# A Mamba-like mixer on one core: a skip term seeded by ScalarE, a product summed by accumulating transfers, a mean square moved

## The chip, the cores and the metric

The kernel runs on one core of a Trainium2 chip. The metric is the device time of the whole program in microseconds. Five engines work side by side, each through its own instructions in order: TensorE (PE in the profile, PEld for its weight loads), VectorE (DVE), ScalarE (ACT), GpSimd (POOL) and SyncE (SP), which here only issues DMAs. They meet at semaphores. TensorE writes into the banks of PSUM. A difference of under about 0.5% can't be told from no change here.

## The reference

Input x has 8 sequences of 1024 tokens and 256 channels. The result is x plus an attention-like block plus a feed-forward block, both fed by the layer norm of x. The feed-forward block picks one of 8 experts for each token. The block at issue here is the mixer:

```
zxbcdt = xn @ in_proj_w.T                 # z (512), xBC (640), dt (8 heads)
xBC = silu(causal conv of 4 taps(xBC))    # x_ssm (512), B (64), C (64)
theta = clip(theta_base + lora(xn));  lambda = lambda_base + eta * theta^2
log_z = complex(-lambda * dt, theta * dt) # decay and turn of the state
state recurrence over time, complex, 8 heads x 64 x 32
y = Re(C . state) + x_ssm * D             # D: one number for each head
g = y * silu(z)
g = g * rsqrt(mean(g * g) + 1e-5) * norm_w
out = g @ out_proj_w.T
```

The kernel turns the recurrence into matmuls over chunks of tokens. B and C are multiplied by waves (exponentials times sines). Of C there are two forms: `cin` is C times the decaying wave, and "own C" (`cown`) is B times `cin`, token by token, with complex arithmetic: the real part is b_re times cin_re less b_im times cin_im, the imaginary part b_re times cin_im plus b_im times cin_re.

## The kernel before

Before about 290 us of the span lie the layer norm, the router, the experts and the projections that all tokens share. Nothing there is touched. Then comes the mixer. It walks over 32 macros (`MACROS`) of 256 tokens (`MT`), each of two chunks of 128 tokens (`TPM` = 2, `ch` = 0 or 1). 4 macros make a sequence.

Each engine has a function of its own (`sync_mixer`, `tensor_mixer`, `scalar_mixer`, `vector_mixer`, `gpsimd_mixer`) with small steps, and at its end one loop `for m in range(-BEFORE, MACROS)` that lists the steps in the order in which that engine runs them. `BEFORE` is 3. A step named `front_...` works ahead on macro m+1, m+2 or m+3, a step named `back_...` finishes macro m or starts m+1; the decorator `macro` drops steps whose macro does not exist. So the lists are the schedule: the program has nothing else that orders the work but the semaphore waits inside of the steps.

The steps of one macro, in the order in which data flows:

- SP `load_xn` loads the normed tokens of a macro into one of two buffers `xn_in`. PE `front_x_a`, `front_x_b`, `front_x_c` (L810) project them onto the 5 tiles of xBC in `bank_a`, `bank_b`, `bank_a`; ACT steps of the same names copy them out. PE `front_theta` and ACT `front_lambda` give theta and lambda. PE `front_z_a`, `front_z_b` and ACT `front_z` give the gate.
- DVE `front_conv` does the 15 remaining taps (L1145, ten in one step and five in another), `front_clip` clips theta and multiplies it by dt (L1153, L1156), `front_phase` and `front_decay` are scans, `front_frac` takes whole turns off. ACT `front_trig` and `front_exp` follow, and DVE `front_waves` (L1190, L1193, L1197) multiplies them.
- ACT `front_silu` (L1029) writes `xbc`, of which there is one buffer. SP `bounce` writes B and C to DRAM, `replicate` reads them back onto all rows (`rep`).
- DVE `front_cin` (L1203 to L1208) and `front_cown` (L1213 to L1218) form the two products of C; ACT `front_bpart` and DVE `front_bup` that of B. SP `stack_grow`, `stack_cin`, `stack_bup`, `stack_cown` then restack each result by four DMAs from SBUF to SBUF.
- ACT `front_skip` (L1037) writes D times x for a whole macro into one of two SBUF buffers `x_skip`. It is four activations of 256 columns.
- PE `front_turn` and `back_turn` transpose x and B in `bank_t`; ACT `front_tok` and `back_b` copy them out. PE `back_scores` (L891, L895) waits for all four stacks, DVE `back_mask` (L1231) masks the scores, PE `back_update` (L908), DVE `back_state` (L1239) and POOL `back_state` (L1302) carry the state on.
- PE `back_y` builds y of one chunk in `bank_y`. Its first matmul multiplies `x_skip` by the identity (L917, 512 columns); 8 and 8 further ones (L922, L926) add to it. DVE `back_gate` (L1249) multiplies y by the gate into `g`.
- ACT `back_square` squares `g`. PE `back_out` (L935) and `back_square_sum` (L943) write `bank_o`. DVE `back_ms` (L1256) turns the sum of squares into the mean plus eps, POOL `back_rms` takes it to the power -1/2, and DVE `back_final` (L1264) scales the output and adds `plus_tile`, which holds x plus the scaled expert row. SP `store` writes it out.
- POOL `back_gather` gathers the expert rows, ACT `back_scale` scales them, POOL `back_add_x` adds x by a DMA that accumulates.

A projection counts as two matmul instructions for each of its float32 products, so `front_x_a` shows as 8 and `back_y` as 2, 16 and 16.

## Time and profile before

| what | value |
|---|---|
| median of 3 runs | 1214.87 us (1214.17 to 1218.6) |
| profiled execution | 1216.32 us |
| its span | 1213.3 us |
| mean granted clock of TensorE in it | 0.944 |
| busy share of the span: PE, DVE, ACT, POOL | 87%, 84%, 69%, 28% |
| chain that ended last: DVE, PE, issue | 44%, 15%, 13% |

The span goes from the first to the last instruction; the rest of the profiled execution's time, 3.0 us, lies around it. A busy share over the whole span mixes the first 290 us with the mixer, so the views of the mixer alone are the ones to read. In a timeline the duration of an instruction or group overlaps the next one's start a little, as the engines are pipelined. What one costs its engine is the time from its start to the start of the next.

### The profile page before, as it was taken

How to read it: one execution, taken by the hardware profiler on the slowest of the kernel's cores; microseconds unless marked ns; L12 is line 12 of the kernel's file. 1: busy time of each engine (PE TensorE's matmuls, PEld its weight loads, DVE VectorE, ACT ScalarE, POOL GpSimd, SP SyncE). 2: the span in 40 equal slices, each digit the busy share in tenths (PEclk: the TensorE clock that was granted, in tenths of full speed). 3: DMA queues.
4: the chain of work that ended last, by engine and by line, in shares of the span. 5: the costliest groups of instructions: out<-in, count | busy, mean ns of one | idle time of the engine just before them, and what ended most of it. 6: DMA issues, size and time to landing. Idle time of an engine off the chain costs nothing.

```text
span 1213.3 us, 26160 instructions
## 1 busy us (share of the span) xinstructions
PE 1058.6 (87%) x8826; PEld 827.8 (68%) x8827; DVE 1019.1 (84%) x1870; ACT 834.9 (69%) x1517; POOL 334.1 (28%) x371
## 2 busy tenths in 40 slices
PE   4772288864799999999999999999999999999886
PEld 2341265543587888787887787877788778878675
DVE  5657922224999999999999999999999999999952
ACT  2441211114988888888888888888888888888750
POOL 2112666620122222223223222222222322222220
PEclk9895589997799999999999999999999999999987
DMA  7993145552445545454555544444554555454440
GB/s 229 356 374 130 36 139 164 155 123 70 130 137 152 158 146 151 146 155 148 158 143 154 156 153 145 152 151 150 154 156 145 151 157 153 144 156 146 129 147 15
DMA packets 144270, 185.53 MB, mean 153 GB/s; under 512 B 20143, under 2 KB 101344, under 8 KB 143761
## 3 DMA queue, kind: packets, MB, share of 16 engines
q1 hardware_dynamic: 113520, 138.31, 34.0%
q0 software_dynamic: 15744, 26.23, 10.7%
q10 hardware_dynamic: 14880, 19.40, 4.7%
q8 instruction: 69, 1.13, 0.4%
q14 instruction: 57, 0.46, 0.1%
HBM read 75.99 MB, written 40.63 MB: 96 GB/s over the span
## 4 chain that ended last, share of the span: by engine, by line
DVE 44%; PE 15%; issue 13%; DMA 2%; ACT 1%; SPq 1%; DVEq 1%; POOL 0%; POOLq 0%; ACTq 0%
DVE conv L1145 11%; PE ps L810 5%; DVE att L1231 3%; DVE g L1249 2%; DVE decay L1178 2%; DVE prod L1204 2%; DVE prod L1203 2%; DVE prod L1214 2%; DVE prod L1213 2%; DVE o_tile L1264 2%; DVE phase L1170 2%; PE ps L935 2%; DVE cown L1218 1%; DVE state L1239 1%; DVE lam L1162 1%
## 5 line engine op out<-in xcount | busy, mean ns | idle before, releaser
L810 PE MATMUL ps<-xn_in,win 128*128 128x256 f32 x1152 | 289.5, 393 | 25.4 <-DMA xn_in<-xnT_d 16.4
L810 PEld LDWEIGHTS ps<-xn_in,win 128*128 128x128 f32 x1152 | 214.0, 195 | 56.3 <-issue 14.5
L1145 DVE SCALAR_TENSOR_TENSOR conv<-x_pre,col,conv 128x256 f32<-128x256 f32 x480 | 195.1, 476 | 16.2 <-ACT conv L977 16.2
L1302 POOL TENSOR_TENSOR state_in<-state,cin_s 128x256 f32<-128x256 f32 x56 | 45.0, 803 | 386.9 <-DVE state L1239 386.9
L935 PE MATMUL ps<-wout,g 128*128 128x256 f32 x512 | 126.7, 392 | 3.9 <-DVE o_tile L1264 3.3
L935 PEld LDWEIGHTS ps<-wout,g 128*128 128x128 f32 x512 | 96.9, 195 | 20.0 <-issue 6.1
L1321 POOL TENSOR_TENSOR rms<-ms,cst 128x1 f32<-128x1 f32 x64 | 46.8, 732 | 221.2 <-DVE ms L1256 221.2
L631 DVE TENSOR_TENSOR r_tiles<-ps,r_expw 128x256 f32<-128x256 f32 x72 | 30.6, 425 | 90.0 <-issue 51.6
L534 PE MATMUL ps<-r_expw,r_tiles 128*128 x288 | 79.7, 420 | 11.6 <-issue 11.3
L922 PEld LDWEIGHTS ps<-att,x_tok 128*64 128x64 f32 x1024 | 54.6, 136 | 49.6 <-issue 34.9
L561 ACT ACTIVATE r_tiles<-ps 128x1024 f32<-128x1024 f32 x18 | 18.4, 1023 | 99.6 <-remote 60.9
L977 ACT ACTIVATE conv<-ps,col 128x256 f32<-128x256 f32 x160 | 83.6, 571 | 0.0
L1231 DVE TENSOR_TENSOR att<-ps,cst 128x1024 f32<-128x1024 f32 x64 | 77.1, 1205 | 5.8 <-PE ps L895 5.8
L1094 ACT ACTIVATE b_tok<-ps 128x512 f32<-128x512 f32 x64 | 37.6, 587 | 61.6 <-PE ps L879 61.6
L516 POOL DMA_INDIRECT r_tiles<-xn_d,e_tokens x72 | 69.1, 960 | 31.3 <-issue 19.7
L534 PEld LDWEIGHTS ps<-r_expw,r_tiles 128*128 128x128 f32 x288 | 54.3, 204 | 33.4 <-issue 27.2
L891 PE MATMUL ps<-cown_s,grow_s 64*128 64x128 f32 x1024 | 74.8, 286 | 1.7 <-DMA cown_s<-cown 1.5
L1037 ACT ACTIVATE x_skip<-xbc,col 128x256 f32<-128x256 f32 x128 | 54.6, 499 | 28.5 <-PE ps L926 28.5
L1308 POOL DMA_INDIRECT plus_tile<-expert_d,slot_of x64 | 69.1, 1079 | 18.4 <-issue 15.2
L1314 POOL DMA_DIRECT2D plus_tile<-x x64 | 61.4, 1123 | 39.8 <-ACT plus_tile L1101 39.7
L922 PE MATMUL ps<-att,x_tok 128*64 128x128 f32 x1024 | 70.0, 279 | 1.0 <-DVE att L1231 1.0
L943 PEld LDWEIGHTS ps<-cst,gsq 128*128 128x128 f32 x512 | 65.8, 194 | 7.4 <-issue 5.5
(170 smaller groups left out, 2390.2 us busy)
## 6 DMA issues: line engine op xcount, KB each, us to landing
cin_s<-cin SPq DMA_DIRECT2D x128, 129.0 KB, 2.3
rep<-bc_d SPq DMA_DIRECT2D x128, 128.0 KB
grow_s<-grow SPq DMA_DIRECT2D x128, 128.0 KB, 2.1
bup_s<-bup SPq DMA_DIRECT2D x128, 128.0 KB, 2.1
cown_s<-cown SPq DMA_DIRECT2D x128, 128.0 KB, 2.9
expert_d<-r_tiles ACTq DMA_DIRECT2D x18, 512.0 KB
xn_d<-r_tokens SPq DMA_DIRECT2D x16, 512.0 KB, 8.6
xnT_d<-r_tiles ACTq DMA_DIRECT2D x16, 512.0 KB, 7.2
```

What stands on the lines that cost most here:

```text
L516: pool.indirect_dma_start(e_in[b][:, t, :], None, xn_d, bass.IndirectOffsetOnAxis(ap=e_tokens[b][:, t:t + 1], axis=0)).then_inc(e_loaded[b ...
L534: last = nc.tensor.matmul(e_Y[b][:, t // 2, (t % 2) * D_MODEL:(t % 2 + 1) * D_MODEL], e_xT[b][:, kt, t * P:(t + 1) * P], w8[:, bass.ds(e + ...
L810: last = nc.tensor.matmul(dst, win[:, kt, n * P:(n + 1) * P], xn_in[b][:, kt, :], start=(kt == 0), stop=(kt == KT - 1))
L891: nc.tensor.matmul(bank_s[:, e, q * P:(q + 1) * P], grow_s[b][both(e), place(q), here], cown_s[b][both(e), place(q), here], start=True, st ...
L922: nc.tensor.matmul(bank_y[both(e), q * P:(q + 1) * P], x_tok[b][:, ch, own], att[ch][:, e * PAIRS + q, :], start=False, stop=False, skip_g ...
L935: nc.tensor.matmul(bank_o[:, 0:D_MODEL], g[ch][:, q, :], wout[:, q, :], start=(q == 0), stop=(q == PAIRS - 1))
L943: last = nc.tensor.matmul(bank_o[:, D_MODEL:D_MODEL + 1], gsq[:, q, :], k("ones")[:, 0:1], start=(q == 0), stop=(q == PAIRS - 1))
L977: last = nc.scalar.activation(conv[:, ct, :], src[:, d, :], ACT.Identity, bias=c("conv_b", ct), scale=c("conv_w", ct * D_CONV + D_CONV - 1))
L1145: nc.vector.scalar_tensor_tensor(conv[:, ct, :], x_pre[b][:, ct, tap:tap + MT], c("conv_w", ct * D_CONV + tap), conv[:, ct, :], ALU.mult, ...
L1231: nc.vector.tensor_tensor(att[ch][:, :, :], bank_s[:, :, :].rearrange("p e (h t) -> p (e h) t", h=4), k("causal")[:, None, :].broadcast_to ...
L1308: pool.indirect_dma_start(plus_tile[m % 2][ch][:, :], None, expert_d, bass.IndirectOffsetOnAxis(ap=slot_of[:, t:t + 1], axis=0)).then_inc( ...
L1314: pool.dma_start(plus_tile[m % 2][ch][:, :], x[t * P:(t + 1) * P, :], accum_op=ALU.add).then_inc(x_loaded[ch], 16)
```

## The change

Four things are edited, and the order of all five engines' loops is written anew.

- **The skip term.** `front_skip` and `x_skip` go. A new ACT step `back_seed` writes D times x of one chunk straight into `bank_y`, by four activations of 128 columns each. It waits until the chunk before was gated. `back_y` loses its matmul with the identity and begins with a wait for the seed. One matmul ahead of the loop (`opened`) writes the bank once. As the seed reads `xbc` later than `front_skip` did, `xbc` now has three buffers.
- **Own C.** DVE `front_cown` multiplies by b_re into `own[0]` (1024 columns) and by b_im into `own[1]` in two instructions of 512 columns, the first also times -1. The subtraction and addition go. SP `stack_cown` stacks `own[0]` alone, and a new POOL step `add_cown` adds `own[1]` onto it by four accumulating DMAs once that stack has landed. `back_scores` waits for `cown_added`.
- **The mean square** moves from DVE to ACT (`back_ms`).
- **The loops.** All five lists are reordered.

```
-                    sp.wait_ge(s["cown"], 2 * (m + 1))
-                    stack(cown_s[b], cown, MT, cown_landed[b])
+                    sp.wait_ge(s["cown"], 3 * m + 1)
+                    stack(cown_s[b], own[0], MT, cown_landed[b])
...
-                    for landed in (grow_landed, cin_landed, bup_landed, cown_landed):
+                    for landed in (grow_landed, cin_landed, bup_landed, cown_added):
...
-                    pe.wait_ge(s["xd"], m + 1)
-                    after(pe, s["gated"], t)
-                    nc.tensor.matmul(bank_y, ident, x_skip[b][:, :, here], start=True, stop=False, skip_group_check=True)
+                    pe.wait_ge(s["xd"], t + 1)
...
+                def back_seed(m, ch):
+                    t = m * TPM + ch
                     act.wait_ge(s["silu"], m + 1)
+                    act.wait_ge(s["opened"], 1)
+                    after(act, s["gated"], t)
                     for q in range(PAIRS):
+                        last = nc.scalar.activation(bank_y[:, q * P:(q + 1) * P], xbc[m % XBC_BUFS][:, q, ch * P:(ch + 1) * P], ACT.Copy, scale=c("D", q))
                     last.then_inc(s["xd"], 1)
...
+                    nc.scalar.activation(ms[ch][:, :], bank_o[:, D_MODEL:D_MODEL + 1], ACT.Identity, bias=k("eps"), scale=1.0 / D_INNER).then_inc(s["meansq"], 1)
...
+                    nc.vector.tensor_tensor(own[0][:, :, :, :], b_re, cin[:, :, :, 0:MT], ALU.mult).then_inc(s["cown"], 1)
+                    after(dve, cown_added[(m + 1) % 2], STACK * ((m + 1) // 2))
+                    b_im_one = rep[:, 1:2, :].broadcast_to([P, GROUPS2, MT])
+                    nc.vector.scalar_tensor_tensor(own[1][:, 0, :, :], b_im_one, -1.0, cin[:, 1, :, 0:MT], ALU.mult, ALU.mult).then_inc(s["cown"], 1)
+                    nc.vector.tensor_tensor(own[1][:, 1, :, :], b_im_one, cin[:, 0, :, 0:MT], ALU.mult).then_inc(s["cown"], 1)
...
+                def add_cown(m):
+                    b = m % 2
+                    pool.wait_ge(s["cown"], 3 * (m + 1))
+                    pool.wait_ge(cown_landed[b], STACK * (m // 2 + 1))
+                    for half in range(2):
+                        for part in range(2):
+                            pool.dma_start(cown_s[b][part::2, half * GROUPS2:(half + 1) * GROUPS2, :], own[1][half::2, part, :, :], accum_op=ALU.add).then_inc(cown_added[b], 16)
```

The new lists of iteration m, each in order. The second number is the chunk; z_a and z_b are `front_z_a` and `front_z_b`.

- SP: load_xn(m+3), stack_grow(m+1), load_hidden(m+3), load_dt(m+3), stack_cown(m+1), stack_cin(m+1), store(m,0), bounce(m+2), stack_bup(m+1), replicate(m+2), store(m,1). Before: load_xn, stack_grow, load_hidden, load_dt, stack_cin, stack_bup, stack_cown, bounce, store(m,0), replicate, store(m,1).
- PE: x_a(m+3), out(m,0), x_b(m+3), square_sum(m,0), turn(m+1,0), x_c(m+3), update(m,1), y(m,1), turn(m+1,1), theta(m+3), out(m,1), z_a(m+2), square_sum(m,1), back_turn(m+1,0), scores(m+1,0), z_b(m+2), y(m+1,0), back_turn(m+1,1), update(m+1,0), scores(m+1,1).
- ACT: seed(m,1), x_a(m+3), ms(m,0), scale(m,1), x_b(m+3), round(m+2), tok(m+1,0), x_c(m+3), halo(m+3), trig(m+2), square(m,1), exp(m+2), tok(m+1,1), seed(m+1,0), ms(m,1), z(m+2,0), bpart(m+2,0), back_b(m+1,0), silu(m+3), z(m+2,1), bpart(m+2,1), lambda(m+3), back_b(m+1,1), scale(m+1,0), square(m+1,0).
- DVE: final(m,0), frac(m+2), state(m,1), gate(m,1), conv(m+3) taps 0 to 9, clip(m+3), waves(m+2), mask(m+1,0), conv(m+3) taps 10 to 14, final(m,1), cin(m+2), gate(m+1,0), cown(m+2), mask(m+1,1), state(m+1,0), bup(m+2), lamdt(m+3), phase(m+3), decay(m+3). Before: waves(m+1), lamdt(m+2), cin(m+1), gate(m,0), conv(m+2) taps 10 to 14, state(m,0), mask(m,1), decay(m+2), bup(m+1), cown(m+1), ms(m,0), gate(m,1), frac(m+2), final(m,0), conv(m+3) taps 0 to 9, clip(m+3), state(m,1), ms(m,1), phase(m+3), mask(m+1,0), final(m,1).
- POOL: add_x(m,0), gather(m+1,1), state(m,0), gather(m+1,0), rms(m,0), add_cown(m+1), state(m,1), add_x(m,1), rms(m,1).

## Rows read from the trace of the kernel before

**Rows 1.** Busy time by engine from 450 to 1150 us: us (xcount), clock, DMA share, GB/s.
```profile
450.00:1150.00 700.00, 691.12 (x6404) 556.84 (x6400) 697.34 (x1169) 609.81 (x1143) 179.04 (x201) 1.00 0.50 150
```

**Rows 2.** The timeline of VectorE: start us, us, engine, line, operation, count.
```profile
802.31 1.19 DVE L1231 TENSOR_TENSOR att<-ps,cst 128x1024 f32<-128x1024 f32 x1
803.43 0.47 DVE L1264 SCALAR_TENSOR_TENSOR o_tile<-ps,rms,plus_tile 128x256 f32<-128x256 f32 x1
803.82 0.67 DVE L1190 TENSOR_TENSOR epos<-epos,dt_in 128x512 f32<-128x512 f32 x1
...
806.69 0.68 DVE L1162 TENSOR_TENSOR lam<-lam,dt_in 128x512 f32<-128x512 f32 x1
...
817.29 1.22 DVE L1213 TENSOR_TENSOR prod<-rep,cin 128x1024 f32<-128x1024 f32 x1
...
820.95 0.68 DVE L1249 TENSOR_TENSOR g<-ps,z_gate 128x512 f32<-128x512 f32 x1
821.55 0.68 DVE L1183 SCALAR_TENSOR_TENSOR frac<-frac,phase 128x512 f32<-128x512 f32 x1
...
822.54 4.04 DVE L1145 SCALAR_TENSOR_TENSOR conv<-x_pre,col,conv 128x256 f32<-128x256 f32 x10
826.50 0.68 DVE L1153 TENSOR_SCALAR theta<-ps 128x512 f32<-128x512 f32 x1
...
827.83 0.41 DVE L1239 TENSOR_TENSOR state<-ps,state_in 128x256 f32<-128x256 f32 x1
```

**Rows 3.** The timeline of TensorE in the same stretch.
```profile
811.71 0.63 PE L867 MATMUL ps<-cst,xbc 128*128 128x128 f32 x4
812.17 1.89 PE L810 MATMUL ps<-xn_in,win 128*128 128x256 f32 x8
813.90 1.89 PE L935 MATMUL ps<-wout,g 128*128 128x256 f32 x8
815.63 1.02 PE L917 MATMUL ps<-x_skip,cst 128*128 128x512 f32 x2
816.58 1.09 PE L922 MATMUL ps<-att,x_tok 128*64 128x128 f32 x16
...
818.62 1.05 PE L943 MATMUL ps<-cst,gsq 128*128 128x1 f32 x8
819.54 1.11 PE L810 MATMUL ps<-xn_in,win 128*128 128x256 f32 x4
...
821.19 1.13 PE L842 MATMUL ps<-hidden,wl2s 49*128 49x256 f32 x4
```

**Rows 4.** The timeline of ScalarE in the same stretch.
```profile
818.80 1.71 ACT L1037 ACTIVATE x_skip<-xbc,col 128x256 f32<-128x256 f32 x4 [0.97 <-PE ps L926]
...
824.66 0.20 ACT L1073 ACTIVATE cin<-decay 128x8 f32<-128x8 f32 x1
```

**Rows 5.** The timeline of SyncE's DMA issues in the same stretch.
```profile
803.92 0.34 SPq L789 DMA_DIRECT2D out<-o_tile  x1
804.31 0.59 SPq L713 DMA_DIRECT2D xn_in<-xnT_d  x1
```

**Rows 6.** Tile xn_in, 450 to 1150 us: its loads and their landing times.
```profile
L713 SPq DMA_DIRECT2D xn_in<-xnT_d x24: 585/586/597, 474.0 to 1107.0; - x24
...
DMA to landing us min/median/max: 4.0/4.2/6.1
```

**Rows 7.** The timeline of GpSimd, 800 to 828.5 us.
```profile
821.65 1.92 POOL L1314 DMA_DIRECT2D plus_tile<-x  x2
```

**Rows 8.** Tile plus_tile in the same stretch: its DMAs' landing times.
```profile
DMA to landing us min/median/max: 3.7/3.7/3.7
```

**Rows 9.** The timeline of TensorE late in the span.
```profile
1179.23 0.66 PE L879 MATMUL ps<-cst,bup_s 128*128 128x128 f32 x4 [1.84 <-DMA bup_s<-bup]
1179.72 3.47 PE L935 MATMUL ps<-wout,g 128*128 128x256 f32 x8
```

**Rows 10.** TensorE's busy time and granted clock in one microsecond.
```profile
1180.00:1181.00 1.00, 1.00 (x4) 0.50 0.98 205
```

More of the change, by code:

```diff
@@ L645, in mixer_and_experts @@
             "gated", "meansq", "xplus", "final", "stated", "angle", "lamdt", "headdec", "cb", "quadgrow", "bquad", "quaddec",
-            "cquad", "dquad", "rmsd", "eidx", "statein", "repd", "tail", "apart", "signed", "lcdec", "lmasked", "lsum", "lexpd",
-            "lbdec", "lscored", "bpart", "bprod", "cprod", "eposd", "statedec", "waved", "xtok")}
+            "cquad", "dquad", "rmsd", "eidx", "statein", "repd", "tail", "apart", "signed", "lcdec", "lmasked", "lsum",
+            "lexpd", "lbdec", "lscored", "bpart", "cprod", "eposd", "waved", "xtok", "opened")}
         hidden_loaded = [sem(f"hidden_loaded{b}") for b in range(2)]
+        cown_added = [sem(f"cown_added{b}") for b in range(2)]
         xn_loaded, dt_loaded = [sem(f"xn_loaded{b}") for b in range(2)], [sem(f"dt_loaded{b}") for b in range(2)]
@@ L663, in whole_mixer @@
             eneg, epos = wb("eneg", [P, GROUPS2, MT]), wb("epos", [P, GROUPS2, MT])
-            trig, wave, grow, bpart, bup, cown = (wb(n, [P, 2, GROUPS2, MT]) for n in ("trig", "wave", "grow", "bpart", "bup", "cown"))
+            trig, wave, grow, bpart, bup = (wb(n, [P, 2, GROUPS2, MT]) for n in ("trig", "wave", "grow", "bpart", "bup"))
+            own = [wb(f"own{n}", [P, 2, GROUPS2, MT]) for n in range(2)]
             prod = [wb(f"prod{n}", [P, 2, GROUPS2, MT]) for n in range(2)]
@@ L674, in whole_mixer @@
             x_pre = [wb(f"x_pre{b}", [P, XBC_T, MT + D_CONV - 1]) for b in range(2)]
-            conv, xbc = wb("conv", [P, XBC_T, MT]), wb("xbc", [P, XBC_T, MT])
+            conv, xbc = wb("conv", [P, XBC_T, MT]), [wb(f"xbc{n}", [P, XBC_T, MT]) for n in range(XBC_BUFS)]
             z_gate = [wb(f"z_gate{b}", [P, PAIRS, MT]) for b in range(2)]
-            x_skip = [wb(f"x_skip{b}", [P, PAIRS, MT]) for b in range(2)]
             x_tok = [wb(f"x_tok{b}", [P, TPM, D_INNER]) for b in range(2)]
@@ L741, in replicate @@
                     after(sp, s["bpart"], 2 * m)
-                    after(sp, s["cown"], 2 * m)
+                    after(sp, s["cown"], 3 * m)
                     sp.wait_ge(bc_out, 16 * (m + 1))
@@ L796, in sync_mixer @@
                     load_dt(m + 3)
+                    stack_cown(m + 1)
                     stack_cin(m + 1)
+                    store(m, 0)
+                    bounce(m + 2)
                     stack_bup(m + 1)
-                    stack_cown(m + 1)
-                    bounce(m + 2)
-                    store(m, 0)
                     replicate(m + 2)
@@ L866, in front_turn @@
                     for q in range(PAIRS):
[L867 removed]
+                        last = nc.tensor.transpose(bank_t[:, q * P:(q + 1) * P], xbc[m % XBC_BUFS][:, q, ch * P:(ch + 1) * P], ident)
                     last.then_inc(s["xturned"], 1)
@@ L963, in tensor_mixer @@
                     back_square_sum(m, 1)
+                    back_turn(m + 1, 0)
                     back_scores(m + 1, 0)
@@ L1103, in back_square, with back_ms @@
                 @macro
+                def back_ms(m, ch):
+                    t = m * TPM + ch
+                    act.wait_ge(s["oproj"], t + 1)
+                    after(act, s["rmsd"], t - 1)
+                    nc.scalar.activation(ms[ch][:, :], bank_o[:, D_MODEL:D_MODEL + 1], ACT.Identity, bias=k("eps"), scale=1.0 / D_INNER).then_inc(s["meansq"], 1)
+                @macro
                 def back_square(m, ch):
@@ L1251, in back_ms @@
                 @macro
-                def back_ms(m, ch):
-                    t = m * TPM + ch
-                    dve.wait_ge(s["oproj"], t + 1)
-                    after(dve, s["rmsd"], t - 1)
-                    nc.vector.tensor_scalar(ms[ch][:, :], bank_o[:, D_MODEL:D_MODEL + 1], 1.0 / D_INNER, RMS_EPS, ALU.mult, ALU.add).then_inc(s["meansq"], 1)
-                @macro
                 def back_final(m, ch):
```

119 lines of the change are left out of this document (57 added, 62 removed).

## The prediction

> **What bounds the kernel now.** I read the busy table of the steady stretch first, then the timelines of one iteration on DVE, PE and SP. In 700 us DVE is busy 697.34 us and PE 691.12, at full granted clock, and ACT 609.81 [rows 1]. The reader sees two engines with no holes: the share of the whole span hides that. The loads of xn_in come once a macro, 24 of them from 474.0 to 1107.0 us [rows 6], so a macro takes (1107.0 - 474.0) / 23 = 27.52 us. Of it DVE works 697.34 / 700 x 27.52 = 27.4, PE 27.2, ACT 24.0. An edit that helps only one of DVE and PE would show nothing; this one helps both.
>
> **DVE.** The four own-C instructions and one ms take 820.95 - 817.29 = 3.66 us [rows 2]. A product of 1024 columns costs (806.69 - 803.82 - 0.60) / 2 = 1.13 (three operations lie between those starts, one of 512 columns), one of 512 columns 821.55 - 820.95 = 0.60 [rows 2]. New own C: 1.13 + 0.60 + 0.60 = 2.33. I take the scalar_tensor_tensor of 512 columns at 0.60 too: the frac operation of that kind and size lasts 0.68, like its tensor_tensor neighbour [rows 2]. The saving is 3.66 - 2.33 = 1.33, and some 0.07 for the second ms (0.60 less than nothing is not possible, and 3.66 less two 1.13 and two 0.60 leaves 0.20 with its waits as the upper bound). DVE: 27.4 - 1.4 = 26.0 us a macro.
>
> **PE.** The identity matmul costs 816.58 - 815.63 = 0.95 [rows 3], twice a macro: 27.2 - 1.9 = 25.3. The one that opens the bank costs under 1 us once.
>
> **ACT.** Four activations of 256 columns for a macro's skip take 1.71, 0.43 each [rows 4]. The seeds are 8 of 128 columns. No ACT instruction of before writes PSUM, so the bounds are the 8-column activation, 0.20, and 0.43: 1.6 to 3.4 us; I take the middle, 2.5, as 128 lies between 8 and 256. Two ms at 0.20 add 0.4 (0.1 to 0.9). ACT: 24.0 - 1.7 + 2.5 + 0.4 = 25.2, between 24.0 and 26.2. The three table loads of a macro stay three in the new list (trig, exp, silu). ACT has room up to DVE's 26.0, at the upper bound just not.
>
> **POOL and the transfers.** Two accumulating DMAs of 128 KB take 1.92 us of issue, 0.96 each, and such DMAs land 3.7 us after issue [rows 7, 8]. Four more make 3.9 us a macro on an engine that is busy 179.04 of 700 us [rows 1]. They hold up state(m,1), add_x(m,1) and rms(m,1) behind them. add_cown(m+1) itself stands behind rms(m,0). From the end of PE's square_sum(m,0): ms 0.2, rms 0.9 (an estimate, a little under POOL's 0.96 for an issue), four issues 3.9, landing 3.7 less the last issue's own 0.96, makes 7.7. PE comes to scores(m+1,0) after turn 0.46, x_c and update 1.65, y 2.04, turn 0.46, theta about 1.1, out 1.73, z_a 1.73, square_sum 0.92, back_turn 0.5: 10.6 [rows 3]. Spare 2.9: hidden. If each issue took twice as long, PE would wait 1.0 at that place. SP issues as many DMAs as before.
>
> The Trainium skill speaks against this part. Its page "SBUF — State Buffer" (section "A bandwidth-pool intuition that's wrong") says that a DMA issued from GpSimd can't get its descriptors written while VectorE holds the shared port, and gives about 3.1 us where 0.62 would do. By it four issues would take 12.4 and PE would wait some 5.6 us in every macro, +160 us. The trace does not bear it out, since the 0.96 per issue stands in a stretch where DVE is busy throughout [rows 1, 7].
>
> **The moved steps: a loop that gets tight.** Without another limit a macro would now take DVE's 26.0. But one chain runs once round the engines in each macro, and the new lists make it longer. Follow it from DVE's gate(m-1,1). DVE must do gate 0.60, ten taps 826.50 - 822.54 = 3.96, clip 827.83 - 826.50 = 1.33, waves 806.69 - 803.82 = 2.87, mask 1.12, five taps 1.98 (half of the ten), final(m-1,1) 0.47 to its end: 12.33 [rows 2]. Then SP, in its own order, stores that tile and only after it issues load_xn(m+3): the store starts 0.02 after final ends and the load 0.39 later, 0.41 [rows 5]. The load lands after 4.2 (4.0 to 6.1) [rows 6]. x_a(m+3) is now the first step of PE's list, and y(m,1) stands behind it: x_a, out and x_b at 1.73 each (813.90 - 812.17 and 815.63 - 813.90), square_sum 0.92, turn 0.46, x_c and update 821.19 - 819.54 = 1.65, y 818.62 - 816.58 = 2.04 and 0.07 until its last matmul ends: 10.33 [rows 3]. Then comes gate(m,1), one macro later. Sum: 12.33 + 0.41 + 4.2 + 10.33 = 27.27, with some 0.1 for three handoffs 27.4.
>
> The same loop before: PE did x_a, turn, x_b, out and y with the identity (3 x 1.73 + 0.46 + 0.95 + 2.04 + 0.07 = 8.7) [rows 3], DVE the gate, frac, final, ten taps and clip (827.83 - 820.95 = 6.88), state, ms and phase (802.31 + 27.52 - 827.83 = 2.0), mask and final (1.12 + 0.47): 10.5 [rows 2]. With SP's 0.41, the landing's 4.2 and the handoffs that is 23.9, 3.6 under 27.52, so it never showed. Now PE's part is 1.6 longer and DVE's 1.8 longer, as waves and five taps come ahead of final(m,1) and phase and frac no longer do. xn_in has two buffers and its buffer has long been free; it is only SP's place behind the store that delays the load. So the period becomes 27.4 where DVE alone would allow 26.0. Landings over 4.2, which were hidden, count now: 27.5 as a mean (27.2 to 27.8 by the shortest landing and by one of 4.6). DVE is then idle for some 1.4 us ahead of gate(m,1), and PE for about 2 ahead of x_a or divided between there and back_turn(m+1,0), which may have to wait for ACT's tok(m+1,1) late in ACT's list.
>
> **The sum.** The loop holds for the macros that are loaded in it, 28 (x_a(m+3) exists up to m = 28): 28 x (27.5 - 27.52) = 0 (-9 to +8). Ramp and tail: the tail has no x_a, is made of waits for PE and saves up to three macros of identity matmuls (3 x 1.9 = 5.7), while own C lands some 7 us later in the ramp, mostly beside conv and waves: +1, between -6 and +7. TensorE's clock: 1.84 us of idleness ahead of a transposition went before a fall of the granted clock to 0.50 (1.2 GHz), and the next 8 matmuls took 3.47 instead of 1.89 [rows 3, 9, 10]. With idle time of up to 2 us at one place in each macro this will happen now and then on the loop; I take 2 falls at 1.6: +3. Against the profiled execution's 1216.3 (span 1213.3 and 3.0 around it) that gives 1220; the median of the runs is 1.5 under that execution, so 1219.
>
> **Rivals.** (1) The load's loop doesn't bind, and DVE does: 26.0 to 26.4. For it: DVE and PE are both full and both get 5 to 7% less work. Against it: every term above is in the trace, and no landing in 24 was under 4.0. 28 x (26.1 - 27.5) = -40: 1175. (2) Slower, by TensorE's clock. The idle 2 us come in one piece ahead of x_a, and the clock falls in about half of the macros, each time 1.6 us on the loop: 14 x 1.6 = 22, 1241. It decides from 4 falls on. For it: [rows 9, 10]. Against: the idle time may split, and dense matmuls follow. (3) Slower, by own C: the four accumulating DMAs are issued or land more than 2.9 us later than the sum says, PE waits in front of scores(m+1,0), the mask comes late and with it final(m,1) on the same loop. One microsecond late costs 28 us: 1247. It speaks against this that its nearest rows leave the spare; for it, that this DMA goes from SBUF to SBUF while add_x reads DRAM.
>
> **Chances.** The loop of the load as summed: 0.57, of which 0.07 faster, 0.38 within and 0.12 slower than the 0.5% (6 us) that can be told. Rival 1: 0.15, faster. Rival 2: 0.15, and rival 3 with lesser lateness on ACT or `rep`: 0.13, slower. Together faster 0.22, same 0.38, slower 0.40. The likeliest case's own range is 1207 to 1232; that which holds 8 in 10 reaches into rivals 1 and 2: 1178 to 1244.
>
> **What would show it.** The chain of waits should have DMA xn_in ahead of PE L810 in nearly every macro, and DVE waiting ahead of gate for PE's L926; the starts of the xn_in loads should be 27.5 apart; DVE's busy share near 26.0 / 27.5 = 95%, PE's 92%. The seeds should take about 0.3 each, the accumulating DMAs about 1 us of issue, and scores should not wait. A period near 26.1 without waits for xn_in shows the loop wrong; a granted clock below 1 throughout the middle shows rival 2; PE waiting for `cown_s` rival 3.

## The result, and the profile after

The median of the changed kernel is 1226.5 us in 9 runs (1220.0 to 1228.0), beside 1215.0 for the kernel before on the same chip: ratio 1.0085, 95% interval 1.0066 to 1.0104. It is 10 us slower. The profiled execution took 1220.1 us, its span 1218.3, against 1216.3 and 1213.3 before. It is one of the two quickest: the others took 1220.0 to 1228.0 us, at mean granted clocks of 0.926 to 0.937 against its 0.938. So the trace below shows about half of the 10 us. The lower clock of the others suggests that the rest is further falls of the clock of the kind seen in it, but they were not traced.

The page, the busy engines and the chain that ended last:

```profile
PE 1007.7 (83%) x8700; PEld 813.0 (67%) x8701; DVE 1010.9 (83%) x1774; ACT 814.3 (67%) x1677; POOL 463.1 (38%) x499
...
DVE 30%; SPq 12%; DMA 12%; issue 11%; PE 8%; POOL 2%; ACT 1%; DVEq 1%; POOLq 0%
DVE conv L1157 12%; DMA cown_s<-own 7%; SPq L753 7%; PE ps L812 3%; SPq L732 2%; DVE att L1243 2%; DMA xn_in<-xnT_d 2%; DMA rep<-bc_d 1%; DVE wave L1205 1%; DVE prod L1216 1%; POOL cown_s L1326 1%; DVE prod L1215 1%; PE ps L893 1%; DVE o_tile L1269 1%; DVE decay L1190 1%
```

GpSimd went from 28% to 38%. VectorE's share of the chain fell from 44% to 30%, and the landing of own C's stack now stands in it with 7%. SyncE's issues in L753, the helper that issues all four stacks, have another 7%.

The steady stretch, the busy table's row that answers to [rows 1]:

```profile
450.00:1150.00 700.00, 646.92 (x6263) 542.64 (x6259) 687.19 (x1084) 590.52 (x1266) 281.38 (x301) 0.99 0.62 169
```

TensorE lost 44 us of work in 700, as it should, but VectorE only 10. GpSimd gained 102, and the DMA share rose from 0.50 to 0.62.

What was waited for in that stretch (us in all, times, longest):

```profile
POOL cown_s L1326 <- DMA cown_s<-own: 63.3, 24, 3.5
...
PE ps L893 <- DMA cown_s<-own: 23.9, 23, 2.9
PE ps L812 <- DMA xn_in<-xnT_d: 19.1, 24, 1.3
...
DVE att L1243 <- PE ps L897: 9.8, 9, 3.1
...
DVE g L1261 <- PE ps L926: 0.5, 2, 0.3
```

PE waits for its load in each macro and for own C in nearly each. DVE hardly waits ahead of the gate (0.5 us), where the forecast had 1.4 us a macro. This view leaves out waits under 0.15 us, so it doesn't tell whether the gate is held up by a little in each macro.

For all kernels the period of a macro is worked out from the trace: the distance from one DVE gate of chunk 1 to the next, 27 of them between ramp and tail. "Falls" counts the falls of the granted clock to 0.50 (1.2 GHz) from 365 to 1100 us. Kernels of one group were timed together and share their runs of the kernel before, whose median was 1215.0, 1211.1, 1212.7 and 1216.0 us in groups 1 to 4 (2 and 3 are one chip at two times). Periods and falls are those of the one profiled execution, the median is over all. Most profiled executions lie within 3 us of it, but that of after took 1220.1 us, of a 1231.2, of b 1242.2, of d 1238.5, of l 1228.3 and of m 1188.6. The median of l leaves out one execution of 1260.0 us in a slower state.

| group | kernel | mean period | median | longest | falls | median us | ratio to before |
|---|---|---|---|---|---|---|---|
| 1 | before | 27.52 | 27.54 | 27.55 | 0 | 1215.0 | |
| 1 | after | 27.72 | 27.40 | 29.88 | 4 | 1226.5 | 1.0085 [1.0066, 1.0104] |
| 2 | a_load_first | 28.03 | 27.69 | 30.28 | 11 | 1222.3 | 1.0077 [1.0043, 1.0111] |
| 2 | b_state_first | 28.44 | 28.35 | 30.53 | 13 | 1236.2 | 1.0201 [1.0177, 1.0225] |
| 2 | c_no_add | 26.34 | 26.30 | 26.62 | 0 | 1173.4 | 0.9682 [0.9662, 0.9701] |
| 2 | d_both | 28.38 | 28.15 | 31.65 | 15 | 1233.6 | 1.0175 [1.0145, 1.0204] |
| 3 | e_old_own | 27.57 | 27.52 | 28.29 | 3 | 1214.2 | 1.0003 [0.9981, 1.0025] |
| 3 | g_cown_early | 28.45 | 28.39 | 30.50 | 13 | 1241.9 | 1.0221 [1.0160, 1.0282] |
| 3 | h_early_load | 28.71 | 28.90 | 30.88 | 18 | 1250.5 | 1.0284 [1.0232, 1.0336] |
| 3 | i_halves | 28.08 | 27.68 | 30.17 | 12 | 1233.0 | 1.0153 [1.0103, 1.0204] |
| 4 | j_dummy_add | 27.27 | 27.38 | 27.72 | 0 | 1212.0 | 0.9981 [0.9963, 0.9999] |
| 4 | k_thin_add | 27.42 | 27.36 | 28.13 | 1 | 1204.2 | 0.9924 [0.9895, 0.9954] |
| 4 | l_sp_order | 27.99 | 27.39 | 30.75 | 8 | 1237.1 | 1.0203 [1.0165, 1.0241] |
| 4 | m_sp_halves | 26.91 | 26.89 | 28.18 | 1 | 1194.1 | 0.9838 [0.9812, 0.9865] |

In the profiled execution of after the 27 periods take 748.5 us against 743.1, the ramp to the first of them 0.6 more and the tail 1.0 less: +5.0 on the span. Of the 27 periods, 23 lie between 27.3 and 28.0 and four are long: 29.3, 28.8, 28.7 and 29.9. Two things are to be explained: why the usual macro is still 27.4 and not 26, and where the four long ones come from.

**The usual macro.** Timeline of VectorE in after, from one gate of chunk 1 to the next (start us, us, then the operation):

```profile
797.83 0.68 DVE L1261 TENSOR_TENSOR g<-ps,z_gate 128x512 f32<-128x512 f32 x1
...
810.86 0.48 DVE L1269 SCALAR_TENSOR_TENSOR o_tile<-ps,rms,plus_tile 128x256 f32<-128x256 f32 x1
...
815.45 1.22 DVE L1226 TENSOR_TENSOR own<-rep,cin 128x1024 f32<-128x1024 f32 x1
...
819.25 0.68 DVE L1235 TENSOR_TENSOR bup<-bup,bpart 128x512 f32<-128x512 f32 x1
819.85 1.11 DVE L1236 TENSOR_TENSOR bup<-bup,bpart 128x512 f32<-128x512 f32 x1
...
825.30 0.69 DVE L1261 TENSOR_TENSOR g<-ps,z_gate 128x512 f32<-128x512 f32 x1
825.91 5.18 DVE L1157 SCALAR_TENSOR_TENSOR conv<-x_pre,col,conv 128x256 f32<-128x256 f32 x10
831.01 0.68 DVE L1165 TENSOR_SCALAR theta<-ps 128x512 f32<-128x512 f32 x1
```

The ten taps take 831.01 - 825.91 = 5.10 us, where they took 3.96 [rows 2]. Instruction by instruction, three of these ten are slow, at 0.75 to 0.81 us from start to start, and seven take the usual 0.40. It is so in nearly every macro: 72 slow taps in the 27 periods, which cost 1.0 us a macro; c and e, which come below, have none. And of two equal operations one after the other, the second takes 1.11 instead of 0.68.

Timeline of GpSimd in the same stretch; the bracket is idle time before the instruction:

```profile
819.43 0.99 POOL L1305 TENSOR_TENSOR state_in<-state,cin_s 128x256 f32<-128x256 f32 x1
...
821.85 0.74 POOL L1333 TENSOR_TENSOR rms<-ms,cst 128x1 f32<-128x1 f32 x1
825.12 3.64 POOL L1326 DMA_DIRECT2D cown_s<-own  x4 [2.53 <-DMA cown_s<-own]
827.46 2.15 POOL L1305 TENSOR_TENSOR state_in<-state,cin_s 128x256 f32<-128x256 f32 x1
```

GpSimd's product of the state stands behind the four adds. Because of them it runs at 827.5, in the middle of the taps, and its record lasts 2.15 us. Records of GpSimd are rough and overlap: the product's begins 0.6 us after the start of the last add, whose own lasts until 828.76, so how much of the 2.15 the taps add is not shown. The product of chunk 0, 0.99, lies beside the slow second operation of `bup`.

The load of xn_in is followed on SyncE and TensorE in the same macro:

```profile
811.75 0.59 SPq L715 DMA_DIRECT2D xn_in<-xnT_d  x1
```

```profile
815.15 1.99 PE L812 MATMUL ps<-xn_in,win 128*128 128x256 f32 x8 [1.01 <-DMA xn_in<-xnT_d]
...
820.43 0.95 PE L943 MATMUL ps<-cst,gsq 128*128 128x1 f32 x8
...
824.16 1.09 PE L926 MATMUL ps<-cin_s,state_in 64*64 64x128 f32 x16
...
832.92 1.16 PE L893 MATMUL ps<-cown_s,grow_s 64*128 64x128 f32 x16 [0.87 <-DMA cown_s<-own]
```

This is the loop that the prediction followed, and it closes without a gap. From the gate at 797.83 to the end of final DVE needs 13.51 us, 0.41 later the load is issued, after 3.40 x_a starts, after 10.10 y is done, and 0.05 later the gate starts at 825.30: 27.47 in all. In the medians of the 27 periods it is 13.44 + 0.42 + 3.35 + 10.11 + 0.05 = 27.37 for a period of 27.40, and in 20 of them the gate starts within 0.06 us of y's end. Yet DVE itself is 98% busy: its own instructions between final and gate fill the same 13.9 us that SyncE, the landing and PE take there, without a pause that can be seen. So two limits are tied, and both contain the slowed taps.

**The long macros.** TensorE round one of them (idle time in the bracket), and its clock in two microseconds of it:

```profile
607.45 0.66 PE L881 MATMUL ps<-cst,bup_s 128*128 128x128 f32 x4
609.94 1.83 PE L893 MATMUL ps<-cown_s,grow_s 64*128 64x128 f32 x16 [1.83 <-DMA cown_s<-own]
611.70 1.12 PE L897 MATMUL ps<-cin_s,bup_s 64*64 64x64 f32 x16
612.74 2.43 PE L812 MATMUL ps<-xn_in,win 128*128 128x256 f32 x8
```

```profile
610.00:612.00 2.00, 2.00 (x22) 1.78 (x24) 1.21 (x2) 0.00 (x0) 0.00 (x0) 0.56 0.40 119
```

A wait of 1.83 us for own C, then a granted clock of 0.56 in the mean over two microseconds, that is at 1.2 GHz for most of them. Scores and projection take 1.83 and 2.43 instead of the 1.16 and 1.99 of other macros. The four falls stand behind waits of 1.83, 2.29, 1.59 and 2.91 us, one in each long macro. The other 19 waits together are 23.9 - 8.6 = 15.3, 0.8 each, with no fall. Three of them, of 1.50, 1.73 and 1.76 us, are about as long as the shortest that a fall followed, so the length of the wait alone doesn't decide it. Without a fall such a wait costs little: the periods of the three are 27.4, 27.7 and 27.6.

### The profile page after: what moved, and what is told of

Read it like the earlier page. It is cut to its first block, busy times and chain, and to the rows that moved or that the text cites. A ratio compares the mean times of both kernels' runs of the same rounds, so it can differ in the third digit from the quotient of the medians.

```text
span 1218.3 us, 26163 instructions
## 1 busy us (share of the span) xinstructions
PE 1007.7 (83%) x8700; PEld 813.0 (67%) x8701; DVE 1010.9 (83%) x1774; ACT 814.3 (67%) x1677; POOL 463.1 (38%) x499
## 3 DMA queue, kind: packets, MB, share of 16 engines
q8 instruction: 68, 1.11, 0.4%
## 4 chain that ended last, share of the span: by engine, by line
DVE 30%; SPq 12%; DMA 12%; issue 11%; PE 8%; POOL 2%; ACT 1%; DVEq 1%; POOLq 0%
DVE conv L1157 12%; DMA cown_s<-own 7%; SPq L753 7%; PE ps L812 3%; SPq L732 2%; DVE att L1243 2%; DMA xn_in<-xnT_d 2%; DMA rep<-bc_d 1%; DVE wave L1205 1%; DVE prod L1216 1%; POOL cown_s L1326 1%; DVE prod L1215 1%; PE ps L893 1%; DVE o_tile L1269 1%; DVE decay L1190 1%
## 5 line engine op out<-in xcount | busy, mean ns | idle before, releaser
L812 PE MATMUL ps<-xn_in,win 128*128 128x256 f32 x1152 | 292.9, 397 | 35.6 <-DMA xn_in<-xnT_d 25.7
L812 PEld LDWEIGHTS ps<-xn_in,win 128*128 128x128 f32 x1152 | 218.5, 197 | 74.9 <-DMA xn_in<-xnT_d 31.4
L1317 POOL DMA_DIRECT2D plus_tile<-x x64 | 94.9, 1482 | 383.2 <-ACT plus_tile L1103 370.4
L1157 DVE SCALAR_TENSOR_TENSOR conv<-x_pre,col,conv 128x256 f32<-128x256 f32 x480 | 223.6, 534 | 12.2 <-ACT x_pre L994 11.3
L1326 POOL DMA_DIRECT2D cown_s<-own x128 | 116.5, 1410 | 122.9 <-DMA cown_s<-own 118.2
L893 PEld LDWEIGHTS ps<-cown_s,grow_s 64*128 64x128 f32 x1024 | 65.8, 195 | 37.4 <-issue 35.2
L1087 ACT ACTIVATE bup<-grow,rep 128x256 f32<-128x256 f32 x128 | 54.5, 496 | 50.9 <-DVE grow L1209 49.3
L1305 POOL TENSOR_TENSOR state_in<-state,cin_s 128x256 f32<-128x256 f32 x56 | 81.2, 1450 | 3.2 <-DVE state L1251 3.1
L1311 POOL DMA_INDIRECT plus_tile<-expert_d,slot_of x64 | 75.7, 1183 | 15.4 <-issue 14.7
L1039 ACT ACTIVATE ps<-xbc,col 128x128 f32<-128x128 f32 x256 | 78.7, 355 | 0.0
L1333 POOL TENSOR_TENSOR rms<-ms,cst 128x1 f32<-128x1 f32 x64 | 52.9, 826 | 48.0 <-ACT ms L1110 47.2
```

Of the source, the lines that this page charges most:

```text
L812: last = nc.tensor.matmul(dst, win[:, kt, n * P:(n + 1) * P], xn_in[b][:, kt, :], start=(kt == 0), stop=(kt == KT - 1))
L893: nc.tensor.matmul(bank_s[:, e, q * P:(q + 1) * P], grow_s[b][both(e), place(q), here], cown_s[b][both(e), place(q), here], start=True, st ...
L1039: last = nc.scalar.activation(bank_y[:, q * P:(q + 1) * P], xbc[m % XBC_BUFS][:, q, ch * P:(ch + 1) * P], ACT.Copy, scale=c("D", q))
L1157: nc.vector.scalar_tensor_tensor(conv[:, ct, :], x_pre[b][:, ct, tap:tap + MT], c("conv_w", ct * D_CONV + tap), conv[:, ct, :], ALU.mult, ...
L1305: nc.gpsimd.tensor_tensor(state_in[1 - ch][:, :, :], state[:, :, :], by.broadcast_to([P, PAIRS, HEADDIM]), ALU.mult).then_inc(s["statein"], 1)
L1317: pool.dma_start(plus_tile[m % 2][ch][:, :], x[t * P:(t + 1) * P, :], accum_op=ALU.add).then_inc(x_loaded[ch], 16)
```

## Experiments

The expectations number their theories. **1**: the loop of the xn_in load sets the period. **2**: VectorE is full, its taps being slowed by GpSimd's product. **3**: what slows the taps is the issuing of the adds. **4**: the chain of own C (stack, adds, scores). **5**: the added traffic, or GpSimd's time for the adds, costs beside that.

**a_load_first: the load taken out of its loop.** SP issues load_xn(m+4) ahead of the store it stood behind.

```
 sp loop:
-                    load_xn(m + 3)
...
                     replicate(m + 2)
+                    load_xn(m + 4)
                     store(m, 1)
```

> The changed kernel with one edit: SyncE issues load_xn(m+4) ahead of store(m,1) and so no longer waits for final(m,1). Theory 1 (the load's loop sets the period of most macros): the waits for xn_in vanish and the period falls from 27.4 (long ones to 29.9) to what the next limit allows; if DVE with its slowed conv is next, 27.2 to 27.4 with no long macros, so about 1215; if DVE were free, 26.5 and 1195. Theory 2 (DVE itself is full at 27.4 because POOL's state product slows its conv; the load only ties with it): period stays 27.3 to 27.4, only the four falls of TensorE's clock and the long macros after them go, 1214 to 1222.

No gain: 1.0077, where both theories had the time at 1222 or below and no falls (the median is 1222.3). The load's loop does not bind alone. Without it PE waits 31.9 us (19 times, 380 to 1090 us) for `bup_s`, the clock falls 11 times, and the taps stay at 530 ns.

**b_state_first: GpSimd's product ahead of the adds.**

```
 pool loop:
-                    add_cown(m + 1)
                     back_state(m, 1)
+                    add_cown(m + 1)
```

> The changed kernel with one edit: on GpSimd state(m,1) stands ahead of add_cown(m+1) instead of behind it. Theory 2: POOL's product then meets the gate (an operand in PSUM) and only the start of conv; conv's mean falls from 0.47 busy each towards 0.42, DVE's own need from 27.3 to about 26.6; but with the load's loop still there (final to load to gate) the loop also shrinks by the same 0.7, so 26.8 to 27.1 and 1205 to 1215. If the slow conv comes from the accumulating DMAs' issue (theory 3), conv stays slow as the issues are still beside it, and the time stays at 1220 to 1228.

Taps and waits in b, 380 to 1090 us:

```profile
L1157 DVE SCALAR_TENSOR_TENSOR conv<-x_pre,col,conv 128x256 f32<-128x256 f32 x375 | 152.4, 477 | 0.0
```

```profile
DVE att L1243 <- PE ps L897: 46.7, 25, 3.8
...
PE ps L893 <- DMA cown_s<-own: 39.2, 25, 2.8
```

The taps are back at 477 ns with all adds still issued beside them. So the product slows them and theory 3 falls. Yet the kernel is slower, 1.0201, beyond both forecasts. GpSimd first waits for DVE's state (61.6 us, 25 times), so the adds go out later, PE waits 39 us for own C and DVE 47 us for the scores.

**c_no_add: without the adds.** The half of own C that b_im gives is left out; both its products on VectorE stay.

```
-                    for landed in (grow_landed, cin_landed, bup_landed, cown_added):
+                    for landed in (grow_landed, cin_landed, bup_landed, cown_landed):
 pool loop:
-                    add_cown(m + 1)
```

> The changed kernel without the four accumulating DMAs of own C (the b_im half is left out of the result; scores wait for the stack alone). Theory 2: POOL runs state(m,1) early, conv is fast again (0.406), DVE needs 26.0; the load's loop, with conv fast, comes to 12.3 + 0.4 + 3.3 + 10.2 = 26.3; period 26.2 to 26.5, so 1185 to 1198. If the loop's own terms were as I predicted (landing 4.2), the period would stay at 27.4 and the time at 1215 or more.

c, the busy row of 380 to 1090 us, and two lines of its groups:

```profile
380.00:1090.00 710.00, 682.11 (x6692) 573.55 (x6691) 706.57 (x1160) 630.87 (x1349) 220.49 (x216) 1.00 0.52 157
```

```profile
L1157 DVE SCALAR_TENSOR_TENSOR conv<-x_pre,col,conv 128x256 f32<-128x256 f32 x404 | 164.3, 477 | 0.0
...
L1235 DVE TENSOR_TENSOR bup<-bup,bpart 128x512 f32<-128x512 f32 x27 | 28.8, 1068 | 0.0
```

0.9682, 12 us under the forecast: everything else in the change is worth 38 us. DVE is full (706.57 of 710) at 26.3 us a macro, and the loop of the load, 12.35 + 0.42 + 3.36 + 10.11 + 0.06 = 26.30 in its medians, is tied with it again. The clock is at full speed. All of the loss hangs on the four adds. The slow operation of `bup`, 0.4 us a macro, comes from the new lists and not from them. The product (the timeline of GpSimd in c) comes ahead of the taps, which start at 824.25:

```profile
823.81 0.62 POOL L1304 TENSOR_TENSOR state_in<-state,cin_s 128x256 f32<-128x256 f32 x1 [1.53 <-DVE state L1250]
```

**d_both: a and b together.** 

> Both edits at once: load_xn ahead of store(m,1), and POOL's state(m,1) ahead of add_cown(m+1). Theory 2: DVE at 26.3 to 26.8 and no load in the loop: 1195 to 1208, and faster than either alone. If own C's landing is the next limit (stack lands, then four adds, then scores), PE waits for cown_s grow beyond 1 us a macro and the period stays at 27 or above, 1210 to 1220.

1.0175, with 15 falls, slower than both forecasts: nothing is gained by removing both at once while the chain of own C stays (PE waits 37.3 us for it).

**e_old_own: the old own C in the new lists**, with the load first as in a.

```
-                    nc.vector.tensor_tensor(own[0][:, :, :, :], b_re, cin[:, :, :, 0:MT], ALU.mult)
-                    nc.vector.scalar_tensor_tensor(own[1][:, 0, :, :], b_im_one, -1.0, cin[:, 1, :, 0:MT], ALU.mult, ALU.mult)
-                    nc.vector.tensor_tensor(own[1][:, 1, :, :], b_im_one, cin[:, 0, :, 0:MT], ALU.mult)
+                    nc.vector.tensor_tensor(prod[0][:, :, :, :], b_re, cin[:, :, :, 0:MT], ALU.mult)
+                    nc.vector.tensor_tensor(prod[1][:, :, :, :], b_im, cin[:, :, :, 0:MT], ALU.mult)
+                    nc.vector.tensor_tensor(own[0][:, 0, :, :], prod[0][:, 0, :, :], prod[1][:, 1, :, :], ALU.subtract)
+                    nc.vector.tensor_tensor(own[0][:, 1, :, :], prod[0][:, 1, :, :], prod[1][:, 0, :, :], ALU.add)
...
-                    add_cown(m + 1)
```

> The changed kernel with own C formed by the four VectorE instructions of before, no adds, and load_xn(m+4) ahead of store(m,1). DVE does 1.26 more a macro than without adds (25.5 busy there), 26.8, nothing slows conv, and no chain through the adds: period 26.7 to 27.0, 1185 to 1200. If it beats the changed kernel by 25 us or more, the accumulating transfers cost more than they saved in this order of work.

1.0003: no difference from before, 27.57 a macro, DVE full (706.33 of 710). The forecast of 1185 to 1200 missed. The seeds, the moved mean square and the new lists alone give nothing: DVE has its old own C, and what the mean square saves (two instructions of 0.07) the slow `bup` of the new lists, 0.4, takes back. From e to c own C takes 27.57 - 26.34 = 1.2 us less a macro, which the adds then give back.

**g_cown_early and h_early_load: own C's stack earlier on SP.** g swaps load_dt and stack_cown; h is g with the load first as in a.

```
 sp loop:
+                    stack_cown(m + 1)
                     load_dt(m + 3)
-                    stack_cown(m + 1)
```

> The changed kernel with one edit: SyncE issues stack_cown(m+1) ahead of load_dt(m+3) instead of behind it. Theory 4 (a loop through own C sets 27.4: mask, five taps, final, cin, gate, own[0], SP's stack, its landing, GpSimd's four adds, their landing, scores, mask again): the stack goes out 1.7 us earlier, so that loop falls to 25.7, and the next limits count: the load's loop and DVE with its slowed conv, 27.0 to 27.3, with few falls of the clock; 1205 to 1215. Theory 2 (DVE alone is full): the same period of 27.3. If nothing of the kind sets it: 1222 to 1228 again.

> The same edit and load_xn(m+4) ahead of store(m,1). Theory 4: both loops are under DVE's own need; the period is DVE's, 26.3 to 27.2 by how much of conv GpSimd's state product slows; 1185 to 1208. If DVE is still stretched by 1.3 us a macro: 27.2 and 1205 to 1210.

Both missed, 1.0221 and 1.0284. What h waits for, 380 to 1090 us:

```profile
PE ps L882 <- DMA bup_s<-bup: 49.0, 24, 4.0
...
DVE att L1244 <- PE ps L898: 44.0, 25, 4.2
```

The wait for `cown_s` gave way to a longer one for `bup_s`, whose stack SP issues last. Its landing takes 3.5 us in h and 3.6 in g (medians), 2.9 in after and 2.1 before. It looks as if an order that serves own C starves B. But a has the same wait and a landing of 3.7 with own C's stack in its old place, so whether SP's order or the company of other transfers makes B late is not settled.

**i_halves: h, and each half's adds wait for that half of the stack alone.**

```
-                    pool.wait_ge(cown_landed[b], STACK * (m // 2 + 1))
                     for half in range(2):
+                        pool.wait_ge(cown_landed[half], 32 * (m + 1))
                         for part in range(2):
                             pool.dma_start(cown_s[b]..., own[1]..., accum_op=ALU.add)
```

> The same as the one before, and each half of own C's stack counts on a semaphore of its own, so that GpSimd's first two adds go out when the first half has landed. Theory 4: adds end 1 to 2 us earlier, GpSimd is free for state(m,1) sooner, conv is less slowed: period 26.2 to 26.8, 1182 to 1198.

1.0153, better than h by 1.3%, so the chain of own C was costing time in h. But the forecast of 1182 to 1198 missed, and PE still waits 46.7 us for `bup_s`.

**j_dummy_add: the same adds, with no scores waiting for them.** They go onto `own[0]` after its stack; scores wait for the stack alone. DVE waits for them before it writes `own[0]` for the next macro, but the trace has no such wait. As in c, the half of b_im is left out.

```
-                    for landed in (grow_landed, cin_landed, bup_landed, cown_added):
+                    for landed in (grow_landed, cin_landed, bup_landed, cown_landed):
...
-                            pool.dma_start(cown_s[b]..., own[1]..., accum_op=ALU.add)
+                            pool.dma_start(own[0]..., own[1]..., accum_op=ALU.add)
```

> The changed kernel with the same four accumulating DMAs of the same size, but they add own[1] onto own[0], which nobody reads after its stack, and scores wait for the stack alone (the b_im half is left out of the result). It has the adds' traffic and GpSimd's time without the chain. Theory 4 (the chain stack, adds, scores costs the time): 1178 to 1190, near the 1173 without adds, DVE full at 26.3 to 26.8. Theory 5 (the transfers' traffic and GpSimd's issue time cost it, by slower landings and a slowed conv): 1205 to 1225.

j, its busy row of 380 to 1090 us, and two groups:

```profile
380.00:1090.00 710.00, 660.84 (x6457) 555.09 (x6455) 705.76 (x1121) 608.69 (x1304) 300.58 (x314) 1.00 0.64 172
```

```profile
L1157 DVE SCALAR_TENSOR_TENSOR conv<-x_pre,col,conv 128x256 f32<-128x256 f32 x390 | 180.7, 532 | 0.0
...
L1304 POOL TENSOR_TENSOR state_in<-state,cin_s 128x256 f32<-128x256 f32 x46 | 73.7, 1603 | 0.0
```

This divides the loss. From c to j (0.9682 to 0.9981, each against before on its own chip) only the presence of the adds differs, and it costs 3.0% or some 36 us. The two traces have 35: 25 in the 27 periods, 8.5 in the ramp and 1.3 in the tail. In the periods DVE is full again, at 27.3, its taps at 532 ns, and the clock does not fall. From j to after (0.9981 to 1.0085) it is the waiting for them: 1.0%, some 13 us, with all four falls.

**k_thin_add: adds of 16 of the 256 columns.** The rest of the half of b_im is left out.

> The changed kernel with the four adds cut to 16 of 256 columns of each group (the rest of the b_im half is left out of the result): an eighth or less of the bytes, the same number of issues and the same chain of waits. Theory 4: the chain still has the stack's landing, four issues and a landing, shortened only by the bytes, about 1 to 1.5 us less: period 26.4 to 27.0 and 1182 to 1205. Theory 5, if it is bytes: 1175 to 1185; if it is GpSimd's issue time and the slowed conv: 1200 to 1215.

```profile
L1157 DVE SCALAR_TENSOR_TENSOR conv<-x_pre,col,conv 128x256 f32<-128x256 f32 x390 | 183.7, 540 | 0.0
```

The bytes are nearly gone, and the taps (380 to 1090 us) are as slow as in after (539 ns), the median period 27.36. It is the place of the adds' issues on GpSimd that counts for them, not the traffic. But the ratio is 0.9924, 1.6% or some 20 us better than after, and against after nothing differs but the size of the adds (and the chip, each ratio being to before on its own). So the bytes cost too. With them PE waits 24.7 us for own C instead of 7.4 and the clock falls four times instead of once. The 27 periods are 8 us longer, the tail 7 and the ramp 2. The medians of the landings are 4.4 us for the adds instead of 3.2, 2.9 for B's stack instead of 2.1, and 4.6 for `rep` instead of 2.9. How this divides further was not looked into; the 20 us here and the 13 of the waiting overlap and can't be added.

**l_sp_order and m_sp_halves: another order for SP.** All four stacks come first in order of need, and the loads of m+4 stand behind replicate. m adds the halves of i. Both are complete kernels.

```
 sp loop, all of it:
+ stack_grow(m+1), stack_cin(m+1), stack_cown(m+1), stack_bup(m+1), store(m,0), bounce(m+2),
+ replicate(m+2), load_xn(m+4), load_hidden(m+4), load_dt(m+4), store(m,1)
```

> The changed kernel, complete, with SyncE's list alone reordered: grow, cin, cown, bup, store(m,0), bounce(m+2), replicate(m+2), then load_xn, load_hidden, load_dt of m+4, then store(m,1). The loads fill the time in which SyncE waited for final(m,1), and own C's and B's stacks go out 0.8 and 2 us earlier. Theory 4: own C's chain lands 2 us earlier, bup too, no load in a loop; DVE sets the period, 26.3 to 27.2: 1180 to 1208. Theory 5 (traffic): later landings eat it, PE waits for bup_s or cown_s again and the clock falls: 1215 to 1245, as in the other two reorderings.

> The same, and GpSimd's first two adds wait only for the first half of the stack. Theory 4: up to 1.5 us earlier and GpSimd free for state(m,1) when DVE has it, conv unslowed: 26.3 to 26.8, 1178 to 1195. Theory 5: like the run before.

l came out at 1.0203, as theory 5 had it: PE waits 41.7 us for own C and for no other transfer of note. m is the only complete kernel that beats both: 0.9838 [0.9812, 0.9865], 1194.1 us, at the upper end of theory 4's range. m, its busy row and its wait for own C, 380 to 1090 us:

```profile
380.00:1090.00 710.00, 672.99 (x6545) 564.12 (x6545) 706.01 (x1135) 621.39 (x1318) 297.39 (x317) 1.00 0.63 174
```

```profile
PE ps L899 <- DMA cown_s<-own: 1.9, 1, 1.9
```

In l, SP's order had moved all the waiting to own C. The halves then take it away, and DVE is full. Its taps:

```profile
L1163 DVE SCALAR_TENSOR_TENSOR conv<-x_pre,col,conv 128x256 f32<-128x256 f32 x399 | 177.8, 514 | 0.0
```

What m leaves to c is 0.6 us a macro, of which the taps at 514 instead of 477 ns are 15 x 0.037 = 0.55 (47 slow taps in 27 periods, against 72 in after). That the step from l to m (3.6%) is so much larger than from h to i (1.3%) fits that h kept its second wait, for B, and that the clock's falls went from 8 to 1; how much is due to each was not taken apart.

## Why the prediction was right, and where its steps were wrong

The time fell into the range: 1226.5 against a likeliest 1219. It is +10 us for a forecast of +4, and by the prediction's own limit of 6 us this is slower, to which it gave 0.40, and not the same, 0.38. That the profiled execution took 1220.1 for a forecast of 1220 is luck, as it was one of the two quickest. The mechanism was right in part, and errors cancelled. Step by step:

**The loop of the load: right, with two terms wrong that cancel.** The median period is 27.40 for a forecast of 27.4, and the loop closes as it was followed: the waits for xn_in ahead of L812 are there, 24 in 24 macros, and the gate starts 0.05 us after y. But the landing was mis-sized, 3.3 us (3.1 to 3.5) instead of 4.2 [rows 6], and DVE's part, with the slowed taps, is 13.44 instead of 12.33. The loads of after, 450 to 1150 us:

```profile
L715 SPq DMA_DIRECT2D xn_in<-xnT_d x25: 585/586/597, 449.8 to 1116.2; - x25
...
DMA to landing us min/median/max: 3.1/3.3/3.5
```

With that landing alone the loop would be 27.27 - 0.9 = 26.4, which is where c runs, with PE waiting for xn_in 26.3 us in 710. The slowed taps bring it back to 27.4. That these two are of one size is luck. The idle time of DVE, forecast at 1.4 us, was taken up by the shorter landing (0.9) and by the second operation of `bup` (0.4), which the prediction didn't have: so loop and DVE are tied, and a, which removed the loop, gained nothing. A landing time read in one order of transfers was taken as a constant for another order; why it is shorter was not tested.

**DVE at 26.0: right in what the change is worth, wrong in what is left.** Own C starts at 815.45 and is done at 817.79, 2.34 for a forecast of 2.33. c has 26.3, of which 0.4 is the second `bup` operation. What was missing is that the adds move GpSimd's product onto the taps. The prediction named state(m,1) as held up behind the adds and did not ask beside what it would then run. In after DVE works 687.19 / 700 x 27.72 = 27.2 us a macro, 98%, and not the 95% forecast; 1.0 of it are the taps.

The Trainium skill says in "SBUF — State Buffer", section "Who interferes with whom", that a VectorE instruction with two SBUF inputs contends with a GpSimd instruction that reads SBUF, and that whichever starts second blocks until the first ends. The traces agree that such a pair contends. All taps and all products of after, 450 to 1150 us (shortest/median/longest, ns):

```profile
L1157 DVE SCALAR_TENSOR_TENSOR conv<-x_pre,col,conv x375: 462/475/921, 463.9 to 1142.3; 128x256 f32<-128x256 f32 x188
```

```profile
L1305 POOL TENSOR_TENSOR state_in<-state,cin_s x44: 968/987/2422, 457.5 to 1131.9; 128x256 f32<-128x256 f32 x44
```

Most taps are not touched, and the slowest takes twice the usual time. In the macro shown the ten taps lose 5.10 - 3.96 = 1.14 us, in three pieces of about 0.4, with undisturbed taps between them while the product's record goes on. That is not one block until the other's end, which the page has. What GpSimd does in those three moments no run here shows.

**GpSimd and own C: the chain was wrong, and this is the step that failed.** The prediction took an issue at 0.96 us, half of the 1.92 that the record of two lasts [rows 7]. The rule for timelines is start to start, and by it four adds cost GpSimd 827.46 - 825.12 = 2.34 us, 0.59 each, instead of 3.9. Here the Trainium skill's page "SBUF — State Buffer", section "A bandwidth-pool intuition that's wrong", has 3.1 us for a transfer issued from GpSimd beside a copy on VectorE, which the prediction priced at 160 us for the kernel; nothing of the kind shows, with DVE 98% busy, though with products and taps and not with such copies. But the prediction let the chain of own C begin at PE's square_sum and rms. The timeline of SyncE in after tells where it does:

```profile
815.66 2.64 SPq L732 DMA_DIRECT2D dt_in<-dtT_d  x4
818.40 2.50 SPq L753 DMA_DIRECT2D cown_s<-own  x4
...
825.37 2.40 SPq L753 DMA_DIRECT2D bup_s<-bup  x4
```

`own[0]` is ready at 816.6, SP is busy with load_dt until 818.3, issues the stack until 820.9, and it lands at 825.1. GpSimd had done rms at 822.6 and waited 2.53 us for that. An add lands 4.4 us after its issue (median; 2.8 to 6.5), the last of the four 5.6 instead of 3.7. In the macro shown, square_sum ends at 821.38. From there rms takes 1.2 us (forecast 1.1), the wait for the stack 2.5 (0), and from the first add to the scores it is 832.92 - 825.12 = 7.8 (6.6 for issues and landing): 11.5 for a forecast of 7.7. PE comes to the scores after 10.7, as forecast (10.6), and waits 0.9. In the mean of the 23 waits it is 23.9 / 23 = 1.0. So the term put at nothing without a reason is the place of own C's stack in SP's queue and its landing. That is rival 3, whose mechanism therefore holds: "four accumulating DMAs are issued or land more than 2.9 us later than the sum says". Its price, 28 us for each microsecond, was too high: by j against after the waiting costs 13 us. Why so little of it shows is argued, not tested: PE also waits for xn_in, 0.8 us a macro, and a wait at the scores may only take the place of that one.

**TensorE's clock: right in kind, 4 falls for 2.** By the four long periods they cost 116.7 - 4 x 27.4 = 7.1 us, 1.8 each with the wait itself, for a forecast of 1.6. They stand at own C and not ahead of x_a, where rival 2 had them; no wait for xn_in exceeds 1.3. The other executions, with lower mean clocks, may have had more.

**PE 25.3: right**, 646.92 / 700 x 27.72 = 25.6. **Ramp and tail +1**: measured -0.4.

**ACT 25.2: wrong, without effect.** It is 590.52 / 700 x 27.72 = 23.4. The seeds came out as costed (four at 1.23, 0.31 each, 2.5 a macro), ms at 0.25. But of the three table loads two are left. ScalarE in after:

```profile
810.98 1.27 ACT L1030 ACTIVATE xbc<-conv 128x1280 f32<-128x1280 f32 x1 [0.93 <-DVE conv L1157]
...
825.16 0.67 ACT L1061 ACTIVATE trig<-frac 128x512 f32<-128x512 f32 x1
...
826.82 0.66 ACT L1117 ACTIVATE gsq<-g 128x512 f32<-128x512 f32 x1
827.49 1.28 ACT L1072 ACT_TABLE_LOAD   x1
```

The sines follow the silu with no exponential between them, and need no load of 1.28 us: 50 loads in 25 macros of this stretch, where before had 75. I had counted changes of function instead of changes of table.
